# Another order of VectorE's steps in the last stage of a two-layer recurrent block

### What does this kernel compute?

```python
def _L1_ffn_ref(x, m1, m2, mb, w1, w2, b2):
    ...
    lr = xf @ m1
    mask_logits = jnp.einsum('bl,lxy->bxy', lr, m2) + mb
    quant_mask = jnp.argmax(mask_logits, axis=-1)
    ...
    mid = jnp.einsum('ai,aji->aj', xf, w)
    relu = jax.nn.relu(mid)
    v = w2p[j, quant_mask]
    res = jnp.einsum('ai,aij->aj', relu, v) + b2
    return res.reshape(x_shape)
...
s = _L1_attn_ref(xn, L1_attn_norm_w, L1_attn_Wq, L1_attn_Wk, L1_attn_Wv, L1_attn_Wo, L1_attn_Wu)
g = _silu(_L1_ffn_ref(xn, L1_ffn_m1, L1_ffn_m2, L1_ffn_mb, L1_ffn_w1, L1_ffn_w2, L1_ffn_b2))
x = x + s * g
```

### Which lines change?

VectorE's list of steps in the last stage gets another order; no instruction and no lag changes. The gate product of the oldest tile comes first, then the bias of the next, then the largest logits (`tops`), then the candidates' maximum, the pick and `h` (`pass_chosen`).

```diff
-            staggered(ve, ALL, [(2, tops), (5, gate), (2, pass_chosen), (4, add_bias)])
+            staggered(ve, ALL, [(5, gate), (4, add_bias), (2, tops), (2, pass_chosen)])
```

### What did one profiled run look like?

The page is one execution under the profiler, slowest core; times in us unless marked ns, Lnnn a source line. Parts: engine busy times, 40 slices in busy tenths (PEclk is TensorE's granted clock), DMA queues, the critical chain, the costliest instruction groups (busy, mean ns, idle before and its releaser), DMA issues. The chain is left out here.

```text
span 5191.5 us, 87908 instructions
## 1 busy us (share of the span) xinstructions
PE 4556.6 (88%) x26928; PEld 2907.7 (56%) x26928; DVE 3329.1 (64%) x6451; ACT 1800.2 (35%) x2980; POOL 1273.0 (25%) x928
## 2 busy tenths in 40 slices
PE   6666999999997888887998989997888888699998
PEld 3442333333333556556997877885444444377776
DVE  8996666666663553533443445665777777588887
ACT  4553555555554342424551114441000000033333
POOL 6772000000000131220000002222222222167776
PEclk9997999999998899988999999999999999899999
DMA  4554434343432222212225753443222222111111
GB/s 145 164 167 107 79 71 75 70 76 66 80 72 64 90 85 85 89 65 93 100 75 184 238 189 127 142 143 98 64 65 60 62 65 65 53 44 54 56 53 51
DMA packets 449097, 483.90 MB, mean 93 GB/s; under 512 B 59921, under 2 KB 360465, under 8 KB 447826
## 3 DMA queue, kind: packets, MB, share of 16 engines
q1 hardware_dynamic: 446674, 472.45, 32.3%
q0 software_dynamic: 2176, 8.39, 0.5%
HBM read 278.01 MB, written 201.88 MB: 92 GB/s over the span
## 5 line engine op out<-in xcount | busy, mean ns | idle before, releaser
L683 DVE TENSOR_REDUCE at_mx<-at_sm 128x1 f32<-128x512 f32 (+3 forms) x1216 | 735.7, 656 | 411.6 <-PE at_sm L576 299.7
L662 ACT ACTIVATE at_pt<-at_st 128x1024 f32<-128x1024 f32 (+2 forms) x640 | 585.1, 937 | 526.3 <-PE at_st L601 361.8
L572 PE MATMUL at_sm<-at_ks,at_qs 96*128 96x512 bf16 (+3 forms) x1536 | 462.7, 346 | 115.9 <-DVE at_mx L683 50.0
L597 PE MATMUL at_st<-at_qs,at_ks 99*128 99x512 bf16 (+3 forms) x1536 | 403.2, 335 | 3.7 <-DMA at_qs<-at_nmt 3.3
L1774 POOL TENSOR_TENSOR rt_qx<-rt_qkT,rt_hm 128x1024 f32<-128x1024 f32 x128 | 241.2, 1906 | 669.0 <-PE rt_p_a L1797 608.2
L572 PEld LDWEIGHTS at_sm<-at_ks,at_qs 96*128 96x128 bf16 x1536 | 151.3, 100 | 377.3 <-DVE at_mx L683 276.6
L1805 PE MATMUL rt_p_r<-rt_st,rt_qkT 128*128 (+3 forms) x640 | 277.2, 531 | 65.9 <-DVE rt_acc L1915 63.5
L1915 DVE SCALAR_TENSOR_TENSOR rt_acc<-rt_p_r,rt_gt,rt_acc 128x128 f32<-128x128 f32 x896 | 304.2, 348 | 24.9
L613 PE MATMUL at_o<-at_pt,at_vs 128*32 128x512 f32 (+3 forms) x3072 | 315.0, 497 | 0.1
L812 POOL MEMSET di_ones<- 128x128 f32 x1 | 0.2, 209 | 1207.2 <-POOLq L66 1207.2
L820 POOL TENSOR_TENSOR di_lg<-di_lg,di_mb 128x1024 f32<-128x1024 f32 x64 | 165.7, 2627 | 530.7 <-ACT di_mb L923 530.7
(11 more groups left out here) (234 smaller groups left out, 9528.7 us busy)
## 6 DMA issues: line engine op xcount, KB each, us to landing
s_ec_t<-di_ect SPq DMA_DIRECT2D x64, 512.0 KB, 2.6
mx_ect<-s_ec_t SPq DMA_DIRECT2D x64, 512.0 KB, 3.5
s_qk_parts<-pr_part_t SPq DMA_DIRECT2D x64, 384.0 KB, 3.8
at_qs<-s_qk_parts SPq DMA_DIRECT2D x192, 128.0 KB, 4.0
at_ks<-s_qk_parts SPq DMA_DIRECT2D x192, 128.0 KB, 6.2
s_v_pad<-pr_vp SPq DMA_DIRECT2D x64, 256.0 KB, 2.5
at_vs<-s_v_pad SPq DMA_DIRECT2D x32, 512.0 KB, 8.3
s_o_t<-at_ot SPq DMA_DIRECT2D x64, 256.0 KB, 2.1
```

The costliest lines, as they stand in the source:

```text
L572: mm = pe.matmul(bank[:, at:at + n], qs[u][0:ROWS, h, i * P:i * P + P], ks[u][0:ROWS, h, part * 512:part * 512 + n], start=True, stop=not ...
L597: mm = pe.matmul(tile[:, at:at + nq], ks[u][0:ROWS + NMAX, h, j * P:j * P + P], qs[u][0:ROWS + NMAX, h, q0:q0 + nq], start=True, stop=not ...
L662: ac.activation(pt[k % 3][:, h0:h0 + per, 0:nq], src, ACT.Exp, scale=DH ** -0.5) \
L683: ve.tensor_reduce(mx[:, part, i, h0:h0 + per], sm[m % 2][:, 0:per * n].rearrange("p (h n) -> p h n", h=per), AX.X, ALU.max).then_inc(sm_r ...
```

### How long did it take before?

| what | value |
|---|---|
| time, median of three executions | 5192.84 us |
| span of the profiled execution | 5191.5 us |
| TensorE (PE) busy in the span | 4556.6 us, 88% |
| VectorE (DVE) busy in the span | 3329.1 us, 64% |
| GpSimd (POOL) busy in the span | 1273.0 us, 25% |
| starts of the `p_m` matmuls (line 2122) of three successive tiles | 4787.95, 4797.44, 4807.57 us |

### What happened to the run time?

Change in run time: +11.8%.

The changed kernel took 5806.43 us (median of four executions, 5801.82 to 5813.88) against 5193.06 us: 1.1178 times the time before, with a 95% interval from 1.1162 to 1.1194. That is 613.4 us more. The profiled execution has a span of 5812.2 us.

What follows compares the result with a forecast made beforehand. The bound was one line per tile without overlap: 6.69, 2.80, 2.37, 3.83 and 0.06 us, 15.75, with handovers about 16.1. Against 9.81 that is 6.3 us more in 62 rounds, 390 us: 5585 us, range 5545 to 5640.

Steps and rivals of the forecast that it cites:

- the main mechanism: Last stage: bias of t-4 ahead of top of t-2 waits for its result, putting p_m through h in one line; 390 us more.
- the sum of that line: Last stage, p_m to the next p_m: durations of before sum to 15.75 us, with handovers about 16.1 us a tile.
- maximum, pick and h, 3.83 us: Last stage, after the candidates on GpSimd: maximum, pick and h take 3.83 us of the line, as before the change.
- from `p_m`'s start to the end of the result, 6.69 us: Last stage, TensorE: p_m's start to the result's end takes 6.69 us of the line, as before the change.
- The lower clock: Last stage, TensorE: being idler, it could run at a lower clock and add more time; no size given.
- The gate product cost nothing at the head of the list: Last stage, VectorE: the gate, now first, finds product and sigmoid ready while VectorE waits anyway, so adds nothing.
- The three handovers: Last stage, between engines on the line: three more handovers, estimated at 0.1 to 0.15 us each.
- The strongest way to a faster end: Last stage: result ready at the bias, gate off the candidates' maximum, period 9.49 us; 20 us less, 5172 us; faster 0.02.

### Why was the prediction wrong?

The direction and the main mechanism were right; the size was not. Forecast were 5585 us, 5545 to 5640; measured were 5806 us, 221 us more.

**The main cause of the slowdown is as forecast.** VectorE's bias of tile t-4 now stands ahead of the largest logits of t-2, and it waits for a result that TensorE issues behind the `p_m` matmuls of t-2. That puts `p_m`, result, bias, `top`, candidates, pick and `h` of a round in one line, without overlap. The bias's idle time for the result rose from 5.7 to 533.0 us. With the bias alone moved ahead, and the gate product left where it was, the kernel took 5841.3 us; with the whole new order kept, but bias and gate one round older, 5244.5 us, against 5193 before.

**The step that failed is the sum of that line**, forecast at 16.1 us a tile, because it took every duration from the kernel before. Two of its terms were too small; the two tiles read took 20.04 and 19.01 us.

- The term "maximum, pick and h, 3.83 us" was 5.40 us. The pick came to run beside GpSimd's rest of h (the operation that makes the low part of `h`) and took 2726 ns in the mean where it had taken 1231. Before, the rest of h waited for ScalarE and began only after the pick had ended. With it held back until the pick was done, the pick took 1225 ns and the kernel 5690.8 us, 115.7 us less. In a tile of the changed kernel the pick began at 5317.78 us, GpSimd's operation ended at 5319.47 and the pick at 5320.56; with the operation held back it ran beside `h`, which has one input in PSUM, and `h` took 1.22 us as ever. The Trainium skill, page "SBUF — State Buffer", section "SBUF: two separate sides", says that VectorE with two SBUF inputs and a GpSimd operation that reads SBUF share a pair of ports as "an exclusive lock, not a bandwidth split". The trace agrees.
- The term "from `p_m`'s start to the end of the result, 6.69 us" was 9.28 and 7.99 us. The granted clock of TensorE was 0.70 between 4800 and 5100 us, and the `p_m` matmuls ran partly at 1.2 GHz: 329.8 us in all, 199.1 before. With products of constant weights, made for nothing, in both of TensorE's waits (for `top` and for `h`) the clock was 1.00 there, `p_m` had 195.4 us, and the kernel took 5685.8 us, 120.6 us less. With only the wait for `h` filled, by logits made three times, the clock was 0.52 over 9.36 us of work without a pause, and the kernel took 5860.2 us; which of the two differences, the wait or the kind of work, kept the clock up stays open. The Trainium skill, page "TensorE: Matmul & The Clock Gate", section "What's actually happening", says that "the default state is throttled, and activity releases the throttle". The run with both waits filled agrees; the run with the logits does not fit it plainly, since TensorE was active there and the clock stayed low.

With GpSimd's operation held back and both of TensorE's waits filled in one kernel, it took 5591.4 us and a tile 15.90 and 16.15 us. So the line and its 16.1 us hold for engines that run undisturbed, and what the forecast lacked are these two terms: 115.7 and 120.6 us, which overlap by 21 us, as together they are worth 215.0.

**The lower clock was named, but given no time.** "A lower clock of the idler TensorE could add more" stood there without a term. TensorE had 18.98 us of work in two tiles of before, some 9.5 us for a tile of 16 us, and a `p_m` at the low level takes 5.49 us instead of 3.06. As an estimate from these rows, one such `p_m` in every second tile, 31 x 2.43 = 75 us, would have passed the upper end of 5640.

**The other points.** The gate product cost nothing at the head of the list, as forecast: it took 425 ns in VectorE's wait. The three handovers that the sum put at 0.1 to 0.15 us each took 0.03 to 0.08 us in the first tile read and 0.03 to 0.16 us in the next. The strongest way to a faster end, that the result would be ready when VectorE comes to the bias, did not occur. Where it did, with the older bias, the time was 5244.5 us and not the 5172 us named, so leaving that wait out was not enough for a gain.

### What carries over to other kernels?

In a software pipeline the order of an engine's steps and the round that each step works on belong together: look at what the step moved ahead waits for, and where the other engine issues that within the round. When a chain is laid out in a line, price its steps for the new overlap: look which operations of VectorE and GpSimd now meet, and price TensorE's steps at the low clock as well if it is to wait. Here a sum by the durations of before came out 221 us short.

### What did the runs show of the hardware that was not expected?

- A held VectorE operation shows as busy, not as idle: the pick had 2.78 us of busy time, of which 1.69 us passed while GpSimd's rest of h was running. The gate product showed the same before the change: 2344 ns in the mean beside the candidates, against 425 after the change.
- The hold works in both directions: GpSimd's `xo`, which met the pick, took 1658 ns in the mean after the change and 738 before, and 733 with the rest of h held back, where it no longer met the pick.
- Work on TensorE does not by itself bring the full clock: in the run with the logits made three times, the granted clock was 0.52 over 9.36 us of logits without a pause, after a wait of 1.81 us. With 128 x 256 products of weights in both waits it was 1.00, and adding that work, some 466 us of TensorE's time, made the changed kernel 120.6 us faster. The two runs differ in the wait filled and in the kind of product, so which of them decides is open.
